# Attention and router products as three float32r products each, with a new order in the first half

### What is the reference?

```python
h = tok(x)          # x: (64, 125, 256) -> (64, 63, 256): stride-2 conv, mean of pairs, layer norm * gamma + beta
h = h + attn(layernorm(h))      # 16 heads of 16, causal, with biases bq, bk, bv, bo
n = layernorm(h)
a = n + rmsnorm(attn_nobias(n) @ wo, attn_norm_w)
dense = a + rmsnorm((silu(a @ w1) * (a @ w3)) @ w2, ff_norm_w)             # FF = 1024
p = softmax(n @ router_w); topw, topi = top_k(p, 2)                        # 8 experts
moe = rmsnorm(sum_k topw_k * (silu(n @ ew1[k]) * (n @ ew3[k])) @ ew2[k], moe_norm_w)
return h + dense + moe
```

### What does the change do?

- The weights of both attentions and of the router are copied to float32r (the high part) by ScalarE, and VectorE subtracts that from the whole for a low part; nT and oT get high and low parts in the same way in each use. Every product with these weights becomes three float32r products summed in PSUM.
- Both attentions share one qE, kT and v. The scores of attention 1 alternate between banks 0 and 4.
- The mask is added to the scores by products with 64 contraction rows each (the mask is the stationary operand), in place of one of 128 rows for each bank.
- The convolution of group g+1 is done in two parts at the head of an iteration, two tiles to a bank, and no longer in four parts within the loop of attention 1. The first layer norm's normalising goes to ScalarE, its gamma and beta to GpSimd.
- On TensorE, the turn of n, queries and keys of group g+1 come ahead of the turn of o of group g; with it the order of the other queues changes.

```diff
-            qE.append(s1(f"qE{a}", [P, C, 2 * T, 2, SLOT]))
-            kT.append(s1(f"kT{a}", [P, T, C, P]))
-            v.append(s1(f"v{a}", [P, T, H, 2, VW]))
...
+        attnw = s1("attnw", [P, 8, C, D], F32R)
+        nx = s1("n1", [P, T, SENT])
+        n = [n0, nx[:, :, 0:D]]
+        qE = s1("qE", [P, C, 2 * T, 2, SLOT])
+        kT = s1("kT", [P, T, C, P])
+        v = s1("v", [P, T, H, 2, VW])
+        attnw_whole = beneath("attnw_whole", [P, 8, C, D])
+        attnw_low = s1("attnw_low", [P, 8, C, D], F32R)
+        router_whole = beneath("router_whole", [P, C, E])
+        router_low = s1("router_low", [P, C, E], F32R)
+        router = s1("router", [P, C, E], F32R)
...
+            if j % 2 == 0:
+                return 0
+            return 4 if a else 6 if alone(a, g) else 0
...
+                if k == 0:
+
+                    pool.wait_ge(s_rstd, g * 3 + k + 1)
+                    pool.tensor_tensor(shifted[:], mv[:, :, 0], rstd[:], ALU.mult).then_inc(s_shifted, 1)
+                    pool.wait_ge(s_shifted, g * 2 + 1)
+                    pool.tensor_tensor(shifted[:], zeros[:], shifted[:], ALU.subtract).then_inc(s_shifted, 1)
+
+            def gamma_beta(g):
+                rows = [rowv[:, r:r + 1, :].broadcast_to([P, T, D]) for r in (GAMMA, BETA)]
+                pool.wait_ge(s_xhat, g * T + T)
+                pool.tensor_tensor(h0[:], h0[:], rows[0], ALU.mult).then_inc(s_gamma, 1)
+                pool.wait_ge(s_gamma, g + 1)
+                pool.tensor_tensor(h0[:], h0[:], rows[1], ALU.add).then_inc(s_beta, 1)
...
+            def normalise(g):
+
+                act.wait_ge(s_shifted, g * 2 + 2)
+                for j in range(T):
+                    act.activation(h0[:, j, :], h0[:, j, :], ACT.Identity, scale=rstd[:, j:j + 1], bias=shifted[:, j:j + 1])                       .then_inc(s_xhat, 1)
...
+                if A:
+                    normalise(ga)
...
+            def highs(dst, left, right, right_low, first=True):
+
+                for c in range(C):
+                    pe.matmul(dst, left(c), right(c), start=(first and c == 0), stop=False, skip_group_check=True)
+                    pe.matmul(dst, left(c), right_low(c), start=False, stop=False, skip_group_check=True)
+
+            def lows(dst, left_low, right):
+
+                for c in range(C):
+                    mm = pe.matmul(dst, left_low(c), right(c), start=False, stop=(c == C - 1), skip_group_check=True)
+                return mm
...
+            def conv(g, two):
+
                 if isinstance(g, int):
                     pe.wait_ge(s_fold, 1)
-                elif j == 0:
-                    pe.wait_ge(s_k, g * 4)
-                    pe.wait_ge(s_lgs, g)
-                elif j == 2:
+                elif two == 0:
                     pe.wait_ge(s_rt, PRIME + (g - 1) * 2)
-                pe.wait_ge(s_x[j], g * 16 + 16)
-                project(ps[:, 4 + j, 0:D], lambda c: xT[:, j, c, :], lambda c: convw[:, c, :], XC).then_inc(s_conv, 1)
-
-            def turn_n(a, g):
+                for j in (2 * two, 2 * two + 1):
+                    pe.wait_ge(s_x[j], g * 16 + 16)
+                    mm = project(ps[:, 6 + two, D * (j % 2):D * (j % 2) + D], lambda c: xT[:, j, c, :],
+                                 lambda c: convw[:, c, :], XC)
+                mm.then_inc(s_conv, 1)
...
+                elif gb is not None:
+
+                    pe.wait_ge(s_s_sub, gb * 8 + 8)
                 turn(n[a], 0, s_nT_ps)
...
+                late = 0 if a else 1
+                if late == 0:
+                    pe.wait_ge(s_nT_low, g * 4 + 2 * a + 2)
+                for i in range(2):
+                    for c in range(C):
+                        for k in range(C):
+                            pe.matmul(ps[:, bank(i, c), :], weights(attnw, i, c)(k), nT[:, k, :], start=(k == 0), stop=False,
+                                      skip_group_check=True)
+                            pe.matmul(ps[:, bank(i, c), :], weights(attnw_low, i, c)(k), nT[:, k, :], start=False, stop=False,
+                                      skip_group_check=True)
+                        if late == 0:
+                            lows(ps[:, bank(i, c), :], weights(attnw, i, c), lambda k: nT_low[:, k, :])\
+                                .then_inc((s_q_ps, s_k_ps)[i], 1)
+                if late:
+                    pe.wait_ge(s_nT_low, g * 4 + 2 * a + 2)
+                    for i in range(2):
+                        for c in range(C):
+                            lows(ps[:, bank(i, c), :], weights(attnw, i, c), lambda k: nT_low[:, k, :])\
+                                .then_inc((s_q_ps, s_k_ps)[i], 1)
...
+                    to = ps[:, (2 if a else 6) + j // 2, D * (j % 2):D * (j % 2) + D]
+                    high, low = (lambda k, t=t: t[:, k, P * j:P * j + P] for t in (nT, nT_low))
+                    highs(to, high, lambda k: attnw[:, 4 * a + 2, k, :], lambda k: attnw_low[:, 4 * a + 2, k, :])
+                    mm = lows(to, low, lambda k: attnw[:, 4 * a + 2, k, :])
...
-                elif not alone(a, g):
+                elif not a and not alone(a, g):
                     pe.wait_ge(s_s_sub, g * 8 + k)
                 elif j >= 2:
                     pe.wait_ge(s_s_sub, g * 8 + k - 1)
                 elif a:
-                    pe.wait_ge(s_rt, PRIME + g * 2)
+                    pe.wait_ge(s_k, g * 4 + 4)
+                    pe.wait_ge(s_lgs, g + 1)
...
-                    pe.matmul(ps[:, bank + u, :], identr[:], maskr[:], start=True, stop=False, skip_group_check=True)
+                    rows = slice(P // U * u, P // U * (u + 1))
+                    pe.matmul(ps[:, bank + u, :], maskr[rows, :], identr[rows, :, :], start=True, stop=False,
+                              skip_group_check=True)
...
+                for j in range(T):
+                    highs(to(j), lambda e: oT[:, e, P * j:P * j + P], lambda e: attnw[:, 4 * a + 3, e, :],
+                          lambda e: attnw_low[:, 4 * a + 3, e, :], first=(j % 2 == 0))
+                pe.wait_ge(s_oT_low, g * 4 + 2 * a + 2)
+                for j in range(T):
+                    mm = lows(to(j), lambda e: oT_low[:, e, P * j:P * j + P], lambda e: attnw[:, 4 * a + 3, e, :])
...
+                if isinstance(g, int):
+                    pe.wait_ge(s_aw_low, 3)
+                for j in range(T):
+                    to = ps[:, 4, E * j:E * j + E]
+                    high, low = (lambda k, t=t: t[:, k, P * j:P * j + P] for t in (nT, nT_low))
+                    highs(to, high, lambda k: router[:, k, :], lambda k: router_low[:, k, :])
+                    mm = lows(to, low, lambda k: router[:, k, :])
...
             def half(ga, gb):
                 A, Bh = ga is not None, gb is not None
+                if A:
+                    conv(ga, 0)
                 if Bh:
                     score(1, gb, 0)
+                if A:
+                    conv(ga, 1)
+                if Bh:
                     values(1, gb)
-                if not A:
                     score(1, gb, 1)
-                if A:
-                    conv(ga, 0)
-                for j in range(T):
-                    if Bh:
+                    for j in range(T):
                         turn_p(1, gb, j, 0)
-                        ahead = j + 1 if A else j + 2
-                        if ahead < T:
-                            score(1, gb, ahead)
+                        if j + 2 < T:
+                            score(1, gb, j + 2)
                         turn_p(1, gb, j, 1)
                         weigh(1, gb, j, 0)
                         weigh(1, gb, j, 1)
-                    if A and j + 1 < T:
-                        conv(ga, j + 1)
+                if A:
+                    turn_n(0, ga, gb)
+                    queries_and_keys(0, ga)
                 if Bh:
                     turn_o(1, gb)
                 if not A:
-                    pe.wait_ge(s_oT_a, gb * 4 + 4)
+                    pe.wait_ge(s_oT_low, gb * 4 + 4)
                     place_rows(gb)
                 if Bh:
                     project_o(1, gb)
                 if A:
-                    turn_n(0, ga)
-                    queries(0, ga)
+                    values(0, ga)
                 if A and Bh:
                     place_rows(gb)
-                if A:
-                    keys(0, ga)
-                    values(0, ga)
...
+            def split_attention(a):
+                dve.wait_ge(s_aw_high, a + 1)
+                part = slice(4 * a, 4 * a + 4)
+                dve.tensor_tensor(attnw_low[:, part, :, :], attnw_whole[:, part, :, :], attnw[:, part, :, :].bitcast(F32),
+                                  ALU.subtract).then_inc(s_aw_low, 1)
+                if a:
+                    dve.wait_ge(s_aw_high, 3)
+                    dve.tensor_tensor(router_low[:], router_whole[:], router[:].bitcast(F32), ALU.subtract)\
...
+            def low_n(a, g):
+                for c in range(C):
```

(138 more changed lines are left out.)

82 lines of the change are left out of this document (39 added, 43 removed).

### Where does the old version spend its time?

One profiled execution on the slowest core, in us unless ns is written; L12 is line 12 of the kernel. 1 busy time (PEld: TensorE's weight loads), 2 busy tenths in 40 slices (PEclk: granted clock), 3 DMA queues, 4 the chain that ended last, 5 costly groups with the idle time before them and its releaser, 6 DMA issues.

```text
span 1333.0 us, 23281 instructions
## 1 busy us (share of the span) xinstructions
PE 1158.4 (87%) x7552; PEld 883.5 (66%) x7553; DVE 716.5 (54%) x1762; ACT 440.1 (33%) x931; POOL 389.7 (29%) x428
## 2 busy tenths in 40 slices
PE   3878999899989998998999899989977899999930
PEld 2546677677767776776677677767756677777720
DVE  3425744764475357445644753474445366666647
ACT  0413323332433232323323322433232344444432
POOL 1402413140224023231503140232215433334334
PEclk8869999899989998998999899989987899999975
DMA  7001000000000010000000000000033133333347
GB/s 278 1 0 33 9 25 16 31 32 0 16 31 32 0 37 11 32 16 31 24 8 16 31 32 0 16 0 32 16 127 130 41 91 109 105 111 106 110 144 245
DMA packets 38908, 70.82 MB, mean 53 GB/s; under 512 B 6173, under 2 KB 28512, under 8 KB 36960
## 3 DMA queue, kind: packets, MB, share of 16 engines
q1 hardware_dynamic: 27456, 46.19, 10.7%
q0 software_dynamic: 6672, 17.45, 3.5%
q10 hardware_dynamic: 4752, 6.82, 1.4%
HBM read 44.00 MB, written 27.48 MB: 54 GB/s over the span
## 4 chain that ended last, share of the span: by engine, by line
PE 69%; DVE 13%; issue 7%; ACT 7%; POOL 3%; DMA 0%; DVEq 0%; ACTq 0%; POOLq 0%
PE ps L708 20%; PE ps L866 7%; PE ps L804 5%; PE ps L857 5%; PE ps L787 5%; PE ps L819 4%; PE ps L858 4%; PE ps L859 4%; PE ps L1027 4%; PE ps L778 2%; PE ps L1004 2%; PE ps L1006 2%; PE ps L1005 2%; DVE scores L1121 2%; DVE mx L1119 2%
## 5 line engine op out<-in xcount | busy, mean ns | idle before, releaser
L1148 DVE SCALAR_TENSOR_TENSOR gate<-gate,ps 128x512 f32<-128x512 f32 x64 | 44.0, 688 | 182.2 <-ACT gate L570 182.2
L396 POOL TENSOR_TENSOR vare<-mv,epsv 128x4 f32<-128x4 f32 x24 | 4.8, 199 | 441.6 <-DVE mv L1100 441.6
L531 ACT ACTIVATE pT<-ps 128x512 f32<-128x512 f32 x128 | 76.5, 597 | 166.5 <-PE ps L804 166.5
L708 PE MATMUL ps<-nT,attnw 128*128 128x512 f32 x256 | 119.9, 618 | 7.0 <-ACT nT L536 7.0
L866 PE MATMUL ps<-w,hidT 128*128 128x256 f32 x512 | 124.0, 385 | 0.4 <-DVE hidT L1152 0.4
L1119 DVE TENSOR_REDUCE mx<-ps 128x16 f32<-128x1024 f32 x64 | 78.3, 1223 | 73.7 <-PE ps L787 73.7
L857 PE MATMUL ps<-hdT,w 128*128 128x512 f32 x256 | 109.8, 429 | 7.0 <-DVE hdT_low L1349 4.1
L415 POOL TENSOR_TENSOR kM<-kT,colv 128x512 f32<-128x512 f32 x64 | 65.9, 1040 | 157.8 <-DVE kT L1139 75.7
L804 PE MATMUL ps<-ident,probs 128*128 128x128 f32 x512 | 83.1, 286 | 30.3 <-ACT pT L531 12.4
L524 ACT ACTIVATE probs<-scores 128x1024 f32<-128x1024 f32 x64 | 67.7, 1057 | 120.0 <-DVE scores L1121 120.0
L866 PEld LDWEIGHTS ps<-w,hidT 128*128 128x128 f32 x512 | 94.2, 190 | 14.4 <-DVE hidT L1152 0.8
(11 more groups left out here) (153 smaller groups left out, 2279.8 us busy)
## 6 DMA issues: line engine op xcount, KB each, us to landing
m<-sent SPq DMA_DIRECT2D x72, 130.0 KB, 2.1
xT<-in_x SPq DMA_DIRECT2D x32, 256.0 KB, 4.2
zg<-back SPq DMA_DIRECT2D x8, 1024.0 KB, 6.4
wu_whole<-in_ew SPq DMA_DIRECT2D x1, 4096.0 KB, 14.3
my<-y_mid SPq DMA_DIRECT2D x32, 128.0 KB, 2.4
out<-my ACTq DMA_DIRECT2D x16, 252.0 KB
y_mid<-y SPq DMA_DIRECT2D x7, 512.0 KB, 2.9
attnw<-in_attn_w ACTq DMA_DIRECT2D x1, 2048.0 KB, 11.2
```

Source lines behind the costliest of these rows:

```text
L531: act.activation(pT[:, c, :], ps[:, 2, :], ACT.Copy).then_inc(s_pT_a, 1)
L708: mm = pe.matmul(dst, left(c), right(c), start=(c == 0), stop=(c == chunks - 1))
```

### How long did it take before?

| | |
|---|---|
| median of 3 runs | 1334.62 us (1330.57 to 1335.5) |
| the profiled execution's own time | 1334.96 us, span 1333.0 us |
| mean granted TensorE clock | 0.932 |
| PE busy | 1158.4 us (87%) |
| DVE busy | 716.5 us (54%) |
| ACT busy | 440.1 us (33%) |
| POOL busy | 389.7 us (29%) |
| PE busy, 110 to 810 us | 93 to 96 us of each 100 us, granted clock 0.95 to 1.00 |
| PE busy, 0 to 60 and 60 to 110 us | 35.7 us and 38.8 us, granted clock 0.83 and 0.80 |
| PE busy, 950 to 1333 us (experts and joining) | 297.5 us, granted clock 0.88 |

### What did the forecast say?

TensorE was taken to bound the kernel's first half, busy 93 to 96% between 110 and 810 us. Terms -20 -12 -10 +7 -10 -7 +10 +5 = -37 us gave 1297 us, between 1272 and 1324.

### Faster or slower?

Run time went up by 4.2%.

The changed kernel takes 1389.84 us (median of 4, 1388.26 to 1396.73) against 1334.19 us: ratio 1.0425, 95% interval 1.0408 to 1.0442. It is 55.6 us slower, where 37 us less were forecast.

The account below looks back on a forecast made before the run.

Parts of the forecast that it names:

- wait for o: TensorE before the turn of o: queries, now between last weighing and that turn, hide the 7 us waited there; -7 us.
- Queries and keys: TensorE, 16 turns: 24 float32r products take 5.6 us where 16 records took about 6.9; 1.25 us saved each, -20 us.
- Values and output projection: TensorE, half as wide: 24 products take about 3.0 us, an estimate, against 3.72 and 3.62; -12 and -10 us.
- The router: TensorE, records of 8 columns: no gain from width, 24 cost 0.9 us more each time than 16; +7 us.
- The masks: TensorE: two mask products use different halves of the array; if they overlap partly, 10 of their 46 us go.
- New waits: For low halves of nT and oT, subtracted after ScalarE's copy, and a layer norm crossing four engines; +10 us together.
- The longer prologue: Start of the kernel: the attention weights are split before first use; +5 us.
- The forecast's own other side: Second attention's loop gaps unfilled, VectorE waiting for beta: 6 us in seven iterations, lower clock, 1342 us; slower 0.07.

Follow-up runs that it names:

- 1731: Changed kernel with the old order of the middle, and values, output projection and router as one plain float32 product each; TensorE's loop has 1731 instructions: 1356.10 us.

### Why was the prediction wrong?

**The main cause.** The change moved the turn of n, the queries and the keys of the next group from behind the output projection to ahead of it. Behind it they had covered a chain of work: from that projection over ScalarE (squares), GpSimd (power), VectorE (scaling, hd), TensorE (turn of hd) and ScalarE (high half) to VectorE (low half of hdT). hd is the input of the dense feed-forward, hdT the same turned. In the changed kernel the chain takes 14 us, from 544 to 558 us, and only 4 us of values and placing stand right behind the projection. TensorE waited 28.2 us for the low half of hdT and 10.1 us for hd in six iterations, where it had waited 2.3 us in all. With the old order of these steps put back on all engines, the kernel took 1353.2 us in place of 1389.8: 36.6 of the 55.6 us.

Kernel before, TensorE and then VectorE's hd:

```profile
503.87 6.70 PE L708 MATMUL ps<-attnw,oT 128*128 128x256 f32 x16 [0.69 <-ACT oT L562]
510.41 1.04 PE L714 MATMUL ps<-ident,n 128*128 128x128 f32 x8
...
524.02 1.04 PE L714 MATMUL ps<-ident,hd 128*128 128x128 f32 x8
...
527.00 0.50 PE L857 MATMUL ps<-hdT,w 128*128 128x512 f32 x1 [0.40 <-DVE hdT_low L1349]
```

```profile
514.73 1.23 DVE L1339 TENSOR_TENSOR hd<-rt,n 128x1024 f32<-128x1024 f32 x1
```

Changed kernel, the same two products that need hd and its low half:

```profile
550.02 1.09 PE L767 MATMUL ps<-ident,hd 128*128 128x128 f32 x8 [1.69 <-DVE hd L1445]
...
558.19 0.79 PE L943 MATMUL ps<-hdT,w 128*128 128x512 f32 x1 [5.76 <-DVE hdT_low L1456]
```

**The step that failed.** The prediction credited the new order with 7 us, for a wait for o (the attention's result) that it would hide, and put what the order would uncover at nothing. It did hide that wait: 1.5 us are left of 7.2. The prediction asked what the moved products would cover in their new place and never what they had covered in the old one. The rows of before could have answered: after the output projection's end at 510 us hd was ready at 516 and its low half at 527 us, and the products in between (n, queries, placing, keys, values) kept TensorE busy until then.

**Within that chain.** VectorE's two small picks (128x32 each) took 4.35 us together beside two GpSimd additions over 128x1024, and 0.28 us before, when GpSimd was idle. The Trainium skill, "SBUF — State Buffer", section "SBUF: two separate sides", says that a VectorE operation with two SBUF inputs and a GpSimd operation that reads SBUF lock the port pair that they share against each other. By that rule, the trace agrees: place and filled, each with an input in PSUM, took 0.18 and 0.16 us; the picks, with both inputs in SBUF, stood until GpSimd's end at 554.5 us; and GpSimd's first addition, begun beside VectorE's hd (two SBUF inputs, 1.23 us), took 3.40 us in place of 2.37. Moving only the picks behind the low half gave 12 us, for the stall then held up the next probabilities (TensorE's waits for them grew from 9.7 to 28.4 us). With the old order put back the picks took 0.18 us each again, so the 36.6 us hold both the lost cover and this stall; no run parts them further.

**The second cause was in no term and no rival.** A float32 product became three float32r ones, and TensorE's loop grew from 1700 to 1811 instructions. In the changed kernel 54 more instruction packets were moved (70 against 16), and TensorE stood 1.5 to 2.1 us at each of six jumps back, with nothing that it waited for by the profile. The 16 records of convolution behind each jump took 5.40 us, and 3.70 with the loop written out. Writing the loop out took 17.5 us off the changed kernel and 19.2 us off the one with the old order. It still moved 58 instruction packets, so the cost lies in the jump and not in the fetching. Length as such is not the condition: in the kernel before, with its 1700 instructions untouched, 160 idle instructions ahead of the loop brought the 54 packets and 2.2 us an iteration, and 256 of them did not. The Trainium skill, "Runtime: NRT & Kernel Launch", section "Instruction fetch mechanics", says that a taken branch to a target outside the window of two pages held on chip forces a fetch before execution goes on. The forced fetch agrees with packets and gap; the window does not, since the loop of 1700 instructions is longer than two pages of 256 and jumped back without a packet. The Trainium skill gives TensorE room for 2048 instructions (128 KiB) there, more than any loop here has, and yet loops of 1700 (at one place of three), 1731 and 1811 were fetched anew; what decides between them no run here shows.

**The savings were right in sum, in part by luck.** Queries and keys were forecast at -20 us and came to about -21 (1.2 to 1.4 us each time). Values and output projection, forecast at -12 and -10, gave about -8 and -5; the estimate had taken the tail of the last record for work. The router, forecast at +7, cost 7 to 8. The masks, forecast at -10, gave -19 (0.64 to 0.34 us a pair, 64 pairs). Together that is -46 us at the full clock, against -45 forecast, because two errors of 9 us cancelled.

**The other terms against it.** New waits were put at +10 us in all. TensorE shows no wait for the low halves of nT or oT in six steady iterations; the wait for the high half of oT rose from 4.8 to 9.6 us. The longer prologue was put at +5. The first store came 10 us later in the changed kernel, and 3 us later with both causes taken away. In the first 110 us TensorE's waits for n grew from 17.9 to 21.8 us and those for probabilities from 3.1 to 7.2.

**Where the savings went.** With the old order put back and the loop written out the kernel only drew level (1334.0 us). Of the 5.7 us an iteration that the products had given, busy time kept 3.0 (116.0 to 113.0 us), while the mean granted clock was 0.93 in place of 0.97. Part of it is the convolution at the head of the iteration, which took 5.39 us for its first 16 records in all six iterations, at a granted clock of 0.68, where the next 16 took 3.72. Idle time grew from 8.0 to 10.0 us. TensorE's waits for pT (the turned probabilities) and for the probabilities came to 30.8 us in six iterations against 10.7; the convolution, which used to stand between these steps, no longer does, and that this is the reason was not tested. Waits for o and v that went made part of it good. What lowers the clock there isn't settled: with the loop written out and the new order kept, the same convolution behind the same router products took 3.70 us in all six.

**The forecast's own other side**, its case for a slower kernel, named the right sign and the wrong place: 6 us in each iteration from the second attention's loop, where the convolution no longer fills the gaps. The iteration did grow by 6.6 us, but that loop's waits for pT and probabilities rose by 17 us in six iterations while its waits for o and v (7.5 and 5.3 us) vanished: 4 us net in six iterations, under 1 us in each.

### What carries over to other kernels?

Before products are moved in the queue of the busiest engine, list the chain that they cover where they stand now: what each engine does from the last product ahead of them to the next one that needs a result. A saving of 7 us in sight cost 37 us out of sight here. A change that multiplies instructions inside a loop needs a look at the instruction queue before and after, since a loop that had been held may be fetched at each turn.

### What did the runs show of the hardware?

- TensorE's loop of 1700 instructions brought no further instruction packets at two places in its stream (16 and 17 in the whole run), and 54 more in six jumps at a third, 160 instructions on. Each such jump left a gap of 1.0 to 1.3 us, and the iteration took 2.2 us more. In the changed kernel the gap was 1.5 to 2.1 us.
- Instructions that follow one another without a jump were fetched at no visible cost: written out, the kernel moved 58 instruction packets and had no such gap.
- Behind an idle stretch the clock was the lower of its two levels (1.2 of 2.4 GHz) for a while: after 5.8 us of idling, 12 float32r products of 512 columns started 0.43 us apart (granted clock 0.52 from 558.0 to 563.2 us) and later ones 0.23. The idling of 5.8 us so cost another 2.2.
- The clock can also be low with no gap ahead of it: with the loop written out and the old order, the 16 records of convolution right behind the router's small products took 5.39 us in all six iterations, and the next 16 took 3.72. In the new order, written out, the first 16 took 3.70.
- Two mask products with 64 contraction rows each, on different halves of the array, let the following product start 0.34 us after the pair begins, where two of 128 rows took 0.64. One product of 512 columns follows another in 0.23 us, so the two run largely at the same time. The operands changed places too (the mask became the stationary one), and no run parts the two.
